# Slot addresses as 16-bit words, loaded by TensorE in pieces of 32 and 4

## What was changed

The table holds 16-bit integers in place of 32-bit ones, and a round's 36 words begin every 40 words (80 bytes) in place of every 36 words (144 bytes). VectorE's copy writes the same 144 numbers, now with a gap of 4 words after each 36. TensorE's queue loads the first 32 words at the head of a round and the last 4 before the last quarter, where it loaded 28 and 8.

```diff
+TS = 40
...
-        TABW = at(24992, 4 * GB * TW, I32, 1)
+        TABW = at(24992, 4 * GB * TS, mybir.dt.int16, 1)
...
-                dve.tensor_copy(TABW[:, bass.ds((g & 3) * (GB * TW), GB * TW)],
-                                ps[6][0:1, 8:8 + GB * TW]).then_inc(S["tables_read"], 1)
+                dve.tensor_copy(TABW[:, bass.ds((g & 3) * (GB * TS), GB * TS)].rearrange("p (r s) -> p r s", s=TS)[:, :, 0:TW],
+                                ps[6][0:1, 8:8 + GB * TW].rearrange("p (r s) -> p r s", s=TW)).then_inc(S["tables_read"], 1)
...
-                pe.load(table[0:TW - SB], TABW[0:1, bass.ds((turn & (4 * GB - 1)) * TW, TW - SB)])
+                pe.load(table[0:TW - RB], TABW[0:1, bass.ds((turn & (4 * GB - 1)) * TS, TW - RB)])
                 for r in range(RB):
                     if r == RB - 1:
-                        pe.load(table[TW - SB:TW], TABW[0:1, bass.ds((turn & (4 * GB - 1)) * TW + TW - SB, SB)])
+                        pe.load(table[TW - RB:TW], TABW[0:1, bass.ds((turn & (4 * GB - 1)) * TS + TW - RB, RB)])
```

## What the kernel has to compute

```python
edge_index = jnp.stack([src, dst])
x = _layernorm(x + gcn(x, edge_index, ...))        # one aggregation
x = _layernorm(x + sage(x, edge_index, ...))       # two
x = _layernorm(x + gated_gru(x, edge_index, ...))  # four
x = _layernorm(x + gcn_gcn(x, edge_index, ...))    # two
# every aggregation: out[dst[e]] += h[src[e]] over all edges e (with weights by node degree)
```

## Baseline

| what | value |
|---|---|
| median of 3 runs | 1059.96 us (1059.91 to 1060.31) |
| the profiled execution's own time | 1060.28 us |
| its span | 1058.5 us |
| TensorE multiplies busy (PE) | 932.0 us, 88% |
| VectorE busy (DVE) | 547.9 us, 52% |
| ScalarE busy (ACT) | 311.8 us, 29% |
| L1104, the aggregations' multiplies, x3150 | 613.2 us busy |
| L1061, the multiplies of the rounds, x1088 | 114.6 us busy, 78.9 us idle before them |
| L696, the one-hots, x136 | 155.9 us busy, 26.9 us idle before them |

### Profiler output for the unedited kernel

The page is one execution under the profiler, slowest core; times in us unless marked ns, Lnnn a source line. Parts: engine busy times, 40 slices in busy tenths (PEclk is TensorE's granted clock), DMA queues, the critical chain, the costliest instruction groups (busy, mean ns, idle before and its releaser), DMA issues.

```text
span 1058.5 us, 14933 instructions
## 1 busy us (share of the span) xinstructions
PE 932.0 (88%) x5417; PEld 556.6 (53%) x5418; DVE 547.9 (52%) x1342; ACT 311.8 (29%) x441; POOL 23.6 (2%) x36
## 2 busy tenths in 40 slices
PE   4366655656999999999999999999999999899996
PEld 2255555554456566566445545554564455356454
DVE  8899898886357233266223313332232357534545
ACT  2247788995011110121212212212121234200000
POOL 2100000000000000000000000000000000000000
PEclk9566566555999999999999999999999999999998
DMA  5200000000000000000000000000000000000011
GB/s 135 76 6 10 5 5 5 5 10 2 25 21 23 8 1 2 18 20 25 23 1 1 1 15 1 1 1 15 1 1 25 11 16 20 12 1 1 10 29 32
DMA packets 21256, 16.29 MB, mean 15 GB/s; under 512 B 1405, under 2 KB 20407, under 8 KB 21203
## 3 DMA queue, kind: packets, MB, share of 16 engines
q1 hardware_dynamic: 20610, 14.09, 4.8%
q0 software_dynamic: 592, 1.47, 0.5%
HBM read 10.62 MB, written 4.79 MB: 15 GB/s over the span
## 4 chain that ended last, share of the span: by engine, by line
PE 80%; DVE 10%; ACT 5%; issue 4%; DMA 1%; DVEq 0%; ACTq 0%; SPq 0%
PE windows L1104 54%; PE windows L1061 8%; PE windows L1127 4%; PE windows L1128 4%; DVE arena L696 4%; PE windows L1135 3%; ACT counts L1230 2%; ACT windows L1236 2%; PE windows L1130 2%; PE windows L1129 2%; PE bank L1153 1%; PE windows L1138 1%; PE bank L1163 1%; DVE arena L806 1%; DMA counts<-in_dst 0%
## 5 line engine op out<-in xcount | busy, mean ns | idle before, releaser
L1104 PE MATMUL windows<-counts,arena 125*128 125x500 f16 (+1 forms) x3150 | 613.2, 353 | 5.0 <-DVE arena L812 2.8
L1104 PEld LDWEIGHTS windows<-counts,arena 125*128 125x128 f16 x3150 | 306.7, 97 | 288.7 <-issue 10.9
L1061 PE MATMUL windows<-arena 125*128 125x125 f16 x1088 | 114.6, 289 | 78.9 <-ACT windows L1236 39.1
L696 DVE TENSOR_TENSOR arena<-arena 125x2000 f16<-125x2000 f16 x136 | 155.9, 1198 | 26.9 <-PE windows L1061 25.4
L1061 PEld LDWEIGHTS windows<-arena 125*128 125x128 f16 x1088 | 100.8, 133 | 92.3 <-DVE arena L696 82.1
L811 DVE TENSOR_SCALAR arena<-bank 125x512 f16<-125x512 f32 (+1 forms) x21 | 13.3, 634 | 156.1 <-PE bank L1153 156.1
L1230 ACT ACTIVATE counts<-windows 126x1000 f32 (+2 forms) x79 | 79.1, 1002 | 46.4 <-PE windows L1061 46.1
L1291 ACT ACTIVATE arena<-windows 128x500 f32<-128x500 f32 (+1 forms) x42 | 22.6, 538 | 210.0 <-PE windows L1130 129.6
L1236 ACT ACTIVATE windows<-arena 128x1000 f32<-128x1000 f32 x76 | 76.5, 1007 | 2.4
L849 DVE TENSOR_TENSOR arena<-windows,arena 125x512 f32<-125x512 f32 (+1 forms) x14 | 8.9, 634 | 86.8 <-PE windows L1138 86.8
L1127 PE MATMUL windows<-arena 128*128 128x500 f32 (+1 forms) x112 | 51.5, 540 | 2.1 <-DVE arena L876 2.0
(11 more groups left out here) (270 smaller groups left out, 695.1 us busy)
## 6 DMA issues: line engine op xcount, KB each, us to landing
arena<-in_x SPq DMA_DIRECT2D x1, 1562.5 KB
arena<-in_x SPq DMA_DIRECT2D x4, 250.0 KB
x<-arena SPq DMA_DIRECT2D x4, 250.0 KB
arena<-x SPq DMA_DIRECT2D x4, 250.0 KB
out<-arena SPq DMA_DIRECT2D x4, 250.0 KB
counts<-in_edges SPq DMA_DIRECT2D x1, 781.2 KB
edge_keys<-counts SPq DMA_DIRECT2D x1, 781.2 KB
gate_weights<-counts SPq DMA_DIRECT2D x1, 768.0 KB, 8.4
```

The lines of the kernel that those rows point to most:

```text
L696: dve.tensor_tensor(LM[:, r, :, 0:P, :], IO2.rearrange("p (a n) k -> p a n k", a=1).broadcast_to([P, SB, P, 2]), key.rearrange("p (j a k) ...
L1061: pe.matmul(to[i], LM[:, r, i // 2, :, i % 2], LM[:, r, SB // 2 + i // 2, 0:WC, i % 2], start=False, stop=False, skip_group_check=True).th ...
L1104: i = pe.matmul(agg, part[:, k, :], AT[:, k, o_:o_ + m], start=k == 0 and q == 0, stop=k == NC - 1 and q == len(pin) - 1)
```

## On the chip

New time over old: 1.1832, so slower.

The changed kernel takes 1253.89 us (median of 5 runs, 1253.10 to 1254.57) against 1059.96 us: 1.1832 times as long, 95% interval 1.1819 to 1.1844. That is 194 us more, 5.7 us for each of the 34 rounds.

The account below looks back on a forecast made before the run. TensorE's queue bounds the loop: 3.42 + 1.87 + 0.59 is 5.88 us a round. Loads shrink 1.02 us a round, 35 us in all, at most 27 gained, 15 expected: 1,045 us, range 1,035 to 1,061.

Parts of the forecast that it names:

- TensorE's queue sets the pace of the loop: In the count matrix loop, TensorE's queue fills the whole round, 5.88 us, and VectorE's one-hots wait 25.4 us for it.
- the sum: TensorE's queue in one loop round: 3.42 us of multiplies plus loads of 1.87 and 0.59 us make 5.88 us.
- 32-bit words are priced by 16 bytes: TensorE's address loads in the loop: 257 ns for every 16 bytes, with 78 ns left over.
- a late one partly hides: Load before a round's last quarter: part of it hides behind multiplies in flight, so shrinking it gives back less.
- 32 halfwords are four pieces of 16 bytes, an estimated 1.11 us: New head load of a round, priced by 16 bytes; with 4 halfwords at 0.34 us, loads shrink 1.02 us a round.
- ScalarE's load of a single word, 278 ns: Row of the earlier trace, taken as near 335 ns (price by 16 bytes) and far from 142 ns (price by word).
- The prediction's way to the other side: Loop loads paid by word whatever the width: head load grows 257 ns, 0.1 us lost a round, 1,063 us; slower 0.12.
- Both readings: Price of TensorE's loop loads: 64 ns a word, or 257 ns for every 16 bytes, the second taken as likelier.
- The limit of 27 us on the gain: In the loop VectorE comes next, busy 172.5 of 199.7 us, so at most 27 us can go; 15 us expected.
- Nothing behind the loop changes: The part of the kernel after the count matrix loop was to stay as it was.

## Looking back

### Why the prediction was wrong

The prediction expected 1,045 us; the kernel became 194 us slower. The cause of the measured outcome is the price of a 16-bit word in a load by TensorE's queue: 233 ns each, as if every one were fetched alone, while four 32-bit words cost 257 ns together, 64 ns each. The head load of a round rose from 1,874 to 7,520 ns and the kernel from 1059.96 to 1253.89 us. With only the type of the table changed to 16 bits, in the old layout, it took 1246.47 us; with only the layout changed, 32-bit words, 1065.53 us. With the table of 16-bit words loaded as half as many 32-bit words, the head load took 1,105 ns for the same 64 bytes. The sign is not what costs: unsigned 16-bit words took as long as signed ones. The width of the word is not all of it either, for two 32-bit words took 548 ns and four took 335. The runs show these prices; a fetch for each word fits them, but no run tells a fetch from some other step taken once for each word.

What was right:

- TensorE's queue sets the pace of the loop. In both kernels the first multiply of every round begins 0.50 to 0.53 us after the end of its head load, so each head load holds its round up in full. That the sum came out so well was luck in part. The prediction added 3.42 us of multiplies and loads of 1.87 and 0.59 us to 5.88 us, against a round of 5.87 us; by the starts of the head loads a round took 6.02 us. The sum leaves out the 0.50 us between head load and first multiply, and it adds a late load that the 3.42 us, measured over a whole round, already held. In the changed kernel the same sum is 3.53 + 7.52 + 0.99 = 12.0 us, and a round takes 11.76 us.
- 32-bit words are priced by 16 bytes, or by four words, which is the same here: 78 ns + 256.6 ns for each four. Runs with 32-bit loads of 4, 16 and 32 words took 335, 1,105 and 2,131 ns, where this sum gives 335, 1,104 and 2,131.
- A head load is exposed, and a late one partly hides: with the split of 32 and 4 in 32-bit words, the sum of the two loads unchanged, the kernel lost 5.6 us.

What failed is one step: "32 halfwords are four pieces of 16 bytes, an estimated 1.11 us". It carried a price found on 32-bit words over to another width, which no row of the trace before showed. The step leaned on ScalarE's load of a single word, 278 ns, which is near the price of a 16-byte piece. That row was read for too much. It fits a fetch that costs about as much with one word in it as with four, as does the later of the two loads of one word that TensorE's own queue made ahead of the loop (491 and 314 ns); it doesn't say how many halfwords a fetch carries. The prices say one: loads of 4, 8, 28 and 32 halfwords took 987, 1,920, 6,588 and 7,520 ns, in a line of 233 ns a halfword. The same row, read as the price of one fetch, held the warning: if a load falls back to one word a fetch, the 36 words of a round cost 36 fetches (it came to 7.52 + 0.99 = 8.51 us, in a round that had taken 6.02).

The prediction's way to the other side was too small by the same step. It let a halfword cost what a word costs, 64 ns, and came to 1,063 us. That is near what the layout alone does, 1065.53 us, and far from the width. Both readings took for granted that a narrower word can't be dearer than a wide one; it is 3.6 times as dear.

The limit of 27 us on the gain, where VectorE comes next, was never tested, since the loads didn't shrink. In the kernel that read the same table as 32-bit words they did, from 2,465 to 1,653 ns a round, but the steps that take the words apart cost the queue more than that (some 3.5 us a round, an estimate), and it took 1121.31 us.

The Trainium skill (page "Runtime: NRT & Kernel Launch", section "Instruction fetch mechanics") says of register loads from HBM that they cost about 200 ns a register, even in bulk. The loop's loads here read SBUF. For their 16-bit words the trace agrees in kind, 233 ns a register; for 32-bit words in whole fours it differs, 64 ns, and the measurement decides.

"Nothing behind the loop changes" was off by little: that part became 2.4 us shorter. The granted clock of the first 24 us of it was 0.94 where it had been 0.89, and 112 multiplies fell into them in place of 102, after a loop in which TensorE was busy for 129.6 of 389.1 us where it had been busy for 121.7 of 199.7. How the two hang together was not tried.

### What to carry to other kernels

Keep tables that a queue loads into registers in 32-bit words, loaded in whole fours: here four words cost 335 ns, two words 548 ns and four halfwords 987 ns, and each further halfword cost 3.6 times what a word costs in a four. Before a load's form is changed, look in the trace for a load of just that width and count; a price that fits other forms says nothing of it. A load at the head of a round stands in the queue ahead of every multiply, so add it to the multiplies when looking for what sets the pace, also where the profile shows it only as "issue" or puts the wait down to another engine.

### What was not expected of the hardware

- A 16-bit word costs TensorE's queue 233 ns, signed or not, a 32-bit word in a whole four 64 ns. Two 32-bit words took 548 ns, more than four (335 ns); words left over behind a four were not tried.
- A register step that is recorded with 36 ns took the queue about 0.10 us from one to the next: from the first of twelve to the last, 1.1 us.
- Whether 32-bit words that don't start on a multiple of 16 bytes lose the fast fetch was not tried; every load of several such words here starts a multiple of 16 bytes into the kernel's buffer.
